# A transformer layer on one core: the ternary FFN weights are made by VectorE in 12 steps instead of by GpSimd, and four smaller moves

## The chip, the cores and the metric

The kernel runs on one core of a Trainium2 chip. The metric is the device time of one execution in microseconds, as the median of the runs: before the change 2163.75 us over 3 runs (2162.11 to 2164.17). PE is TensorE, DVE is VectorE, ACT is ScalarE, POOL is GpSimd, and SP is the engine whose queue issues nearly all DMAs.

## The reference

One layer on x of shape (4, 1024, 256), all in float32 (the norm has no weights):

```python
x = x + attention(layernorm(x), w_qkv, w_out)   # 16 heads of 128, 1024 keys, softmax over all keys
x = x + ffn(layernorm(x), w1, w2, w3)

def quantize(w):                                # ternary: -1, 0 or 1
    return clip(round(w / (mean(abs(w)) + 1e-8)), -1, 1)
def ffn(x, w1, w2, w3):                         # w1, w2: 704 x 256, w3: 256 x 704
    h = sigmoid(x @ quantize(w1).T) * (x @ quantize(w2).T)
    return h @ quantize(w3).T
```

So a weight becomes 1 above a threshold of half the mean magnitude, -1 below its negative, and 0 between.

## The kernel before

**Work and stages.** Every matmul of the attention takes its operands as a high and a low float16 part, and three products of the parts replace one float32 product. The attention is 64 heads (4 batches of 16) of two chunks of 512 queries each, 128 chunks in all. A body holds four chunks, called runs r = 0 to 3 here, and a run has four quarters i = 0 to 3, one score tile of 128 queries by 1024 keys in each. Bodies count 0 to 31: body 0 is written out, 1 to 29 are three hardware loops, and 30 and 31 are written out. The FFN follows the last body.

**A quarter.** PE computes a score tile of the next chunk (L565, two banks `s_ps` in turn), then six of the 24 products of probabilities and values (L581), then a unit of projections for a coming head (L543 for queries and keys, L555 for values) or, in the fourth quarter, the output projection (L593). DVE takes the row maximum (L1163) and its bias (L1165), ACT the exponential (L797) and its high part (L806), POOL the low part (L481, `low`), and SP transposes both parts by DMA into `pT` (L301, L305), in order: the transpose of a low part that is not ready holds every later DMA of that queue. DVE also adds the outputs into `acc` (L1190), which needs `rlm` (L1180), splits the weights of the coming heads (L1110, L1155), makes their scales (L1020, L1025 on two columns) and the layer norms of coming tiles (L985 to L1002, one or two tiles in a body). PE's projection unit in the first quarter of a run reuses the bank that L1190 reads, and waits for it (`acc_a`).

**Order.** Each engine has its own stream, written out by hand; semaphores alone tie the streams together. An instruction that waits holds everything behind it on its engine.

**FFN weights.** SP loads them in four DMAs after the first run of body 0 (`ffn_weights`, L335). DVE waits for the last of them before it clears a padding strip (`pad`, L1126, end of the second run), and ACT sums magnitudes from the third run on (L874). In body 30 DVE makes the thresholds (L1134), and POOL makes the ternary weights in 18 steps (`ternary`, L436), one after each `low` of bodies 30 and 31: six halves of the weights, three passes each (below, above, difference).

**The start.** Eight projection units come before body 0 (`FIRST_UNITS`, L223); after the second, PE spreads the second head's weight maxima over the partitions (`spread_maxima`, L516), a transpose, a wait for DVE, and a small matmul.

Of the kernel before, what the change touches and what calls it, by code (L numbers as in the profile page):

```python
# [30 lines left out]
BODIES_B = BODIES // B  # L31
HI, LO = 0, 1
# [28 lines left out]
def layer(nc, x, w_qkv, w_out, w1t, w2t, w3t, out, rows):  # L61
    ctx = ExitStack()
    with ctx:
# [73 lines left out]
        def col(i):  # L137
            return cst[:, i:i + 1]
# [19 lines left out]
        w1_in, w2_in, w3_in = sem("w1_in"), sem("w2_in"), sem("w3_in")  # L158
# [9 lines left out]
        w_step, w_scaled = sem("w_step"), sem("w_scaled")  # L168
        g_sum = sem("g_sum")
# [9 lines left out]
        tile_step = sem("tile_step")  # L179
# [26 lines left out]
        def rows_of(par, count):  # L206
# [28 lines left out]
        def bodies(engine, body):  # L235
# [19 lines left out]
        def has_v(r, last):  # L255
            return not last or r < 2

# [33 lines left out]
        def _(sp):  # L291
# [43 lines left out]
            def ffn_weights():  # L335
                sp.dma_start(w1_raw, w1t.rearrange("(k p) n -> p k n", p=P)).then_inc(w1_in, 16)
                sp.dma_start(w2_raw, w2t.rearrange("(k p) n -> p k n", p=P)).then_inc(w2_in, 16)
                sp.dma_start(w3_raw[:, 0:FULL, :],
                             w3t[0:FULL * P, :].rearrange("(t p) n -> p t n", p=P)).then_inc(w3_in, 16)
                sp.dma_start(w3_raw[TAIL:P, FULL, :], w3t[FULL * P:F, :]).then_inc(w3_in, 16)  # L340
# [10 lines left out]
            def body(it, norms, first=False, pre=False, last=False):  # L351
                for r in range(BODY):
# [14 lines left out]
                    if pre and r == 0:  # L367
                        sp.wait_ge(max_in[0], 16 * (BODIES - 1))
# [33 lines left out]
                    if first and r == 0:  # L402
                        ffn_weights()
# [13 lines left out]
        def _(gp):  # L417
# [18 lines left out]
            def ternary(m):  # L436

                i, half, part = m // 6, m // 3 % 2, m % 3
                signs, w = ((w1q[:, :, 0:F], w1_raw), (w2q[:, :, :], w2_raw), (w3q[:, :, :], w3_raw))[i]
                n = w.shape[1] // 2  # L440
                z = slice(half * n, half * n + n)
                below = neg16[:, 0:n * w.shape[2]].rearrange("p (a b) -> p a b", a=n)
                if part == 0:
                    if m == 0:
                        gp.wait_ge(thr_set, 1)
                    else:
                        gp.wait_ge(ffn_w, m // 3)
                    nc.gpsimd.tensor_scalar(below, w[:, z, :], col(NTHR + i), None, ALU.is_lt)
                elif part == 1:
                    nc.gpsimd.tensor_scalar(signs[:, z, :], w[:, z, :], col(THR + i), None, ALU.is_gt).then_inc(signs_set, 1)  # L450
                else:
                    gp.wait_ge(signs_set, m // 3 + 1)
                    signs = signs[:, z, :]
                    if i == 1:
                        t = slice(FULL * P, F)
                        nc.gpsimd.tensor_tensor(w1q[:, z, F:FT * P], signs[:, :, t], below[:, :, t], ALU.subtract)
# [962 lines left out]
```

## Time and profile before

| | |
|---|---|
| median of 3 runs | 2163.75 us |
| the profiled execution | 2161.27 us |
| its span, first to last instruction | 2159.4 us |
| busy: PE, DVE, ACT, POOL | 98%, 84%, 74%, 55% |
| granted clock of PE, mean | 0.998 |

The span leaves 1.87 us of the profiled execution outside. The busy share of PE counts matmuls whose ends are modelled; a group of six 512-column matmuls starts 1.295 us after the one before it where nothing waits.

### The profile page before, as it was taken

The numbers are of one execution on the slowest core, as the hardware profiler recorded it, in microseconds if no ns is written. First come the engines' busy times: TensorE is split into PE (matmuls) and PEld (weight loads), VectorE is DVE, ScalarE is ACT, GpSimd is POOL, SyncE is SP. The second block draws the span as 40 slices with busy tenths as digits, with TensorE's granted clock in tenths as the row PEclk, the third lists the DMA queues.
The fourth block names the chain that finished last, engine by engine and source line by source line (L and its number), as shares of the span: only waits on it lengthen the run. The fifth ranks groups of instructions, "written<-read, shape, count | busy, mean of one in ns | idle before, by whom it ended". The sixth has DMA issues, their size and how long they took to land.

```text
span 2159.4 us, 46642 instructions
## 1 busy us (share of the span) xinstructions
PE 2123.4 (98%) x13032; PEld 1146.6 (53%) x13032; DVE 1803.5 (84%) x3946; ACT 1600.0 (74%) x2301; POOL 1191.0 (55%) x635
## 2 busy tenths in 40 slices
PE   6999999999999999999999999999999999999899
PEld 3455555555555555555555555555555555555465
DVE  7788788878988888888888888988888888888876
ACT  5777777777777777777777777777777777777544
POOL 3555555555555555555555556555555555559500
PEclk9999999999999999999999999999999999999999
DMA  6998888888888888888788878888888888788511
GB/s 174 184 164 160 158 156 157 161 152 158 159 166 154 163 161 157 159 161 163 158 158 160 162 156 161 158 165 156 163 157 156 157 156 163 154 162 150 94 40 39
DMA packets 1197470, 328.86 MB, mean 152 GB/s; under 512 B 1120816, under 2 KB 1196912, under 8 KB 1197424
## 3 DMA queue, kind: packets, MB, share of 16 engines
q1 hardware_dynamic: 1193280, 324.11, 78.3%
q10 hardware_dynamic: 4144, 4.19, 0.6%
q8 instruction: 23, 0.38, 0.1%
q14 instruction: 23, 0.19, 0.0%
HBM read 49.28 MB, written 4.26 MB: 25 GB/s over the span
## 4 chain that ended last, share of the span: by engine, by line
PE 92%; DVE 2%; SPq 2%; POOL 2%; issue 1%; DMA 1%; ACT 0%; DVEq 0%; ACTq 0%; POOLq 0%
PE o_ps L581 29%; PE s_ps L565 29%; PE u_ps L543 14%; PE u_ps L555 8%; PE u_ps L593 4%; PE o_ps L593 4%; PE s_ps L638 3%; POOL p_hl L481 1%; PE o_ps L759 1%; PE u_ps L759 1%; SPq L305 1%; SPq L301 1%; DMA rows<-cst 0%; DMA pT<-p_hl 0%; DVE cst L1025 0%
## 5 line engine op out<-in xcount | busy, mean ns | idle before, releaser
L481 POOL TENSOR_TENSOR p_hl<-prob,p_hl 128x1024 f16<-128x1024 f32 x512 | 1090.3, 2129 | 816.0 <-ACT p_hl L806 816.0
L797 ACT ACTIVATE prob<-s_ps,nbias,cst 128x1024 f32<-128x1024 f32 x512 | 616.8, 1205 | 425.6 <-DVE nbias L1165 425.2
L1163 DVE TENSOR_REDUCE mx<-s_ps 128x1 f32<-128x1024 f32 x512 | 625.7, 1222 | 252.6 <-PE s_ps L565 245.4
L565 PE MATMUL s_ps<-kT,qT 128*128 128x512 f16 x3072 | 747.8, 379 | 7.5 <-ACT prob L797 7.2
L581 PE MATMUL o_ps<-pT,v 128*128 128x512 f16 x3072 | 746.3, 379 | 3.4 <-DMA pT<-p_hl 3.4
L806 ACT CAST p_hl<-prob 128x1024 f16<-128x1024 f32 x512 | 535.1, 1045 | 44.1
L581 PEld LDWEIGHTS o_ps<-pT,v 128*128 128x128 f16 x3072 | 300.5, 98 | 367.0 <-issue 5.9
L565 PEld LDWEIGHTS s_ps<-kT,qT 128*128 128x128 f16 x3072 | 295.2, 98 | 314.3 <-ACT prob L797 7.7
L543 PE MATMUL u_ps<-xnT,w_hl 128*128 (+1 forms) x1518 | 369.0, 379 | 5.8 <-DVE acc L1190 4.1
L543 PEld LDWEIGHTS u_ps<-xnT,w_hl 128*128 128x128 f16 x1518 | 146.9, 98 | 187.2 <-issue 6.8
L555 PEld LDWEIGHTS u_ps<-w_hl,xnT 128*128 (+1 forms) x3048 | 180.9, 98 | 30.0
L555 PE MATMUL u_ps<-w_hl,xnT 128*128 128x128 f16 x3048 | 190.9, 219 | 0.0
L1190 DVE SCALAR_TENSOR_TENSOR acc<-u_ps,rlm,acc 128x256 f32 (+1 forms) x256 | 113.2, 491 | 16.4 <-DVE rlm L1180 15.0
L1165 DVE TENSOR_SCALAR nbias<-mx,cst 128x1 f32<-128x1 f32 x512 | 109.5, 214 | 18.1
L1190 DVE SCALAR_TENSOR_TENSOR acc<-o_ps,rlm,acc 128x256 f32 (+1 forms) x256 | 111.7, 478 | 0.0
L593 PE MATMUL u_ps<-wo_hl,o_hl 128*128 128x256 f16 x768 | 104.8, 273 | 0.0
L593 PE MATMUL o_ps<-wo_hl,o_hl 128*128 128x256 f16 x768 | 104.8, 273 | 0.0
L797 ACT ACTIVATION_READ_ACCUMULATOR prob<-s_ps,nbias,cst 128x1 f32 x512 | 97.8, 191 | 0.0
L1110 DVE SCALAR_TENSOR_TENSOR w_hl<-w_raw,cst,w_hl 128x768 f16<-128x768 f32 x63 | 97.0, 1540 | 0.0
L593 PEld LDWEIGHTS u_ps<-wo_hl,o_hl 128*128 128x128 f16 x768 | 75.1, 98 | 36.0 <-issue 0.4
L1145 DVE SCALAR_TENSOR_TENSOR kT<-u_ps,kT 128x512 f16<-128x512 f32 x127 | 87.0, 686 | 8.1 <-ACT kT L784 3.5
L1170 DVE SCALAR_TENSOR_TENSOR o_hl<-o_ps,o_hl 128x512 f16<-128x512 f32 x128 | 87.1, 680 | 1.8 <-ACT o_hl L812 1.8
(125 smaller groups left out, 1628.4 us busy)
## 6 DMA issues: line engine op xcount, KB each, us to landing
w_raw<-w_qkv SPq DMA_DIRECT2D x132, 192.0 KB, 2.8
pT<-p_hl SPq DMA_TRANSPOSE x1024, 3.2
wo_raw<-w_out SPq DMA_DIRECT2D x64, 128.0 KB, 2.8
stage<-rows SPq DMA_DIRECT2D x64, 128.0 KB, 3.7
out<-acc SPq DMA_DIRECT2D x16, 256.0 KB, 2.1
acc<-x ACTq DMA_DIRECT2D x1, 2944.0 KB, 14.1
rows<-cst SPq DMA_DIRECT2D x64, 1.0 KB, 3.4
xnT<-stage SPq DMA_TRANSPOSE x47, 2.4
```

The costliest lines, as they stand in the source:

```text
L481: nc.gpsimd.tensor_tensor(p_hl[:, i, LO, :], prob[:, i, :], p_hl[:, i, HI, :], ALU.subtract).then_inc(p_lo, 1)
L543: last = nc.tensor.matmul(bank[:, :], w_hl[:, par, a, k, which * HD:(which + 1) * HD], xnT[:, b, k, bass.ds(x0 + c * CH, CH)], start=n == ...
L555: last = nc.tensor.matmul(bank[:, j * HD:(j + 1) * HD], xnT[:, b, k, bass.ds(x0 + c * CH + j * P, P)], w_hl[:, par, a, k, 2 * HD:3 * HD], ...
L565: last = nc.tensor.matmul(s_ps[i % 2][:, half * CH:(half + 1) * CH], qT[:, par, a, c * CH + i * P:c * CH + (i + 1) * P], kT[:, par, b, hal ...
L581: mm = nc.tensor.matmul(o_ps[c_par][:, :], v[:, par, a, t * P:(t + 1) * P], pT[:, c_par, b, t, :], start=m == 0, stop=m == len(PV) - 1)
L593: last = nc.tensor.matmul(bank[:, j * D:(j + 1) * D], o_hl[:, a, i * P:(i + 1) * P], wo_hl[:, par, b, :], start=n == 0, stop=n == 2)
L797: nc.scalar.activation(prob[:, i, :], s_ps[i % 2][:, :], ACT.Exp, bias=nbias[:, c:c + 1], scale=col(EXP_SC + head_par), accum_out=rsum[:, ...
L806: nc.scalar.copy(p_hl[:, i, HI, :], prob[:, i, :]).then_inc(p_hi, 1)
L1110: nc.vector.scalar_tensor_tensor(out=w_hl[:, par, LO, :, :], in0=w_raw[:, par, :, :], scalar=col(W_MUL + 2 * par), in1=w_hl[:, par, HI, :, :],
L1163: nc.vector.reduce_max(mx[:, c:c + 1], s_ps[i % 2][:, :], X).then_inc(s_max, 1)
L1165: nc.vector.tensor_scalar(nbias[:, c:c + 1], mx[:, c:c + 1], col(EXP_NSC + head_par), LN_P, ALU.mult, ALU.add).then_inc(s_bias, 1)
L1190: last = nc.vector.scalar_tensor_tensor(out=acc[:, z], in0=bank[:, j * D:(j + 1) * D], scalar=rlm[:, RW * c_mod + t:RW * c_mod + t + 1], i ...
```

## The change

POOL's ternary steps are gone. DVE makes each of the six halves in two steps: `below` by a tensor_scalar, then above-minus-below by a scalar_tensor_tensor with the raw weights and `below` as its inputs. The 12 steps stand one at the end of the second quarter (i = 1) of each run, from run 1 of body 28 to run 0 of body 31; four bodies are written out for it instead of two. The load of the FFN weights is cut into six halves, which SP issues one in every second quarter of body 0, and the magnitudes on ACT start two quarters later, each waiting for its own half; `pad` waits for nothing. The last step of a layer norm is applied on ACT (one activation per tile at the end of quarter 2 of run 2) with a factor that DVE makes on one column. The scales of the coming heads are made column by column. In the start, PE puts the third projection unit between the transpose and the small matmul of the second head's maxima, ACT and DVE evict units five to seven earlier, and PE's first unit of body 0 waits for five evictions instead of six.

```diff
+ENDING = 4
-                       (Q_, 0, 1, o_ps[0]), (V_, 0, 1, o_ps[1]), (K_, 1, 0, u_ps[1]), (K_, 1, 1, u_ps[0]))
+                       (Q_, 0, 1, o_ps[0]), (V_, 0, 1, o_ps[1]), (K_, 1, 0, u_ps[0]), (K_, 1, 1, u_ps[1]))
+        UNITS_AT = ((), (4,), (5, 6), (7,))
...
-            with engine.Fori(TILES - AHEAD, BODIES - 2) as it:
+            with engine.Fori(TILES - AHEAD, BODIES - ENDING) as it:
                 body(it, norms=(False, True))
-            body(BODIES - 2, pre=True, norms=(False, True))
-            body(BODIES - 1, last=True, norms=(False, True))
+            body(BODIES - ENDING, pre=True, norms=(False, True), end=0)
+            for end in range(1, ENDING - 1):
+                body(BODIES - ENDING + end, norms=(False, True), end=end)
+            body(BODIES - 1, last=True, norms=(False, True), end=ENDING - 1)
...
+            def ffn_half(j):
+                if j < 4:
+                    sp.dma_start((w1_raw, w2_raw)[j // 2][:, j % 2, :],
+                                 (w1t, w2t)[j // 2][j % 2 * P:(j % 2 + 1) * P, :]).then_inc(half_in[j], 16)
+                    return
...
+                        if first and (CT * r + i) % 2 == 1 and CT * r + i < 12:
+                            ffn_half((CT * r + i) // 2)
-                    if first and r == 0:
-                        ffn_weights()
...
-                        m = CT * r + i - 5 + (CT * BODY if last else 0)
-                        if (pre or last) and 0 <= m < 18:
-                            ternary(m)
...
                 first_unit(u)
                 if u == 1:
+                    maxima_in_rows(1)
+                if u == 2:
                     spread_maxima(1)
...
                             if first and r == 0:
-                                pe.wait_ge(kq_lo, 6)
+                                pe.wait_ge(kq_lo, 5)
...
+            def normalise(it, norms, first, pre):
+                act.wait_ge(factors_set, it + 1)
...
+                for c, tile in norm_tiles(it, norms):
+                    nc.scalar.activation(xn[:, c, :], acc_t[:, tile, :], ACT.Identity, bias=ln_t[:, c:c + 1],
+                                         scale=ln_y[:, c:c + 1]).then_inc(tile_out, 1)
...
-                        if first and 0 <= CT * r + i - 8 < 6:
-                            magnitude(CT * r + i - 8)
+                        if first and 0 <= CT * r + i - 10 < 6:
+                            magnitude(CT * r + i - 10)
...
+                        if CT * r + i == 10:
+                            normalise(it, norms, first, pre)
...
+            def power_of_two(par):
+                for j in range(2):
+                    last = nc.vector.tensor_scalar(col(W_EXP + 2 * par + j).bitcast(I32),
+                                                   col(W_ALL + 2 * par + j).bitcast(I32), 0x7F800000, None,
+                                                   ALU.bitwise_and)
+                return last
...
-                dve.wait_ge(w3_in, 32)
                 nc.vector.memset(w3_raw[0:TAIL, FULL, :], 0.0).then_inc(pad_set, 1)
...
+            def ternary(m):
+                i, half, part = m // 4, m // 2 % 2, m % 2
+                signs, w = ((w1q[:, :, 0:F], w1_raw), (w2q[:, :, :], w2_raw), (w3q[:, :, :], w3_raw))[i]
...
+                if part == 0:
...
+                    nc.vector.tensor_scalar(below, w[:, z, :], col(NTHR + i), None, ALU.is_lt).then_inc(signs_set, 1)
+                else:
...
+                    nc.vector.scalar_tensor_tensor(out=signs[:, z, :], in0=w, scalar=col(THR + i), in1=below,
+                                                   op0=ALU.is_gt, op1=ALU.subtract).then_inc(ffn_w, 1)
...
-                        last = tile_apply(xn[:, c, :], c, tile)
...
+                    elif m == TILE_STEPS:
+                        for c, _ in tiles:
+                            last = nc.vector.tensor_scalar(ln_t[:, c:c + 1], mv[:, c, 0:1], ln_y[:, c:c + 1], -1.0,
+                                                           ALU.mult, ALU.mult)
+                        last.then_inc(factors_set, 1)
...
+                        q = CT * BODY * end + at - 5 if end is not None else -1
+                        if q >= 0 and q % 4 == 0 and q // 4 < 12:
+                            ternary(q // 4)
-                        if last and at == 12:
+                        if last and at == 10:
                             dve.wait_ge(ffn_w, 6)
```

On DVE, the second quarter of run 2 in body 30, before (L1163 is the row maximum that opens a quarter, L1110 the weight split, L1002 the layer norm's last step):

```order
L1163 TENSOR_REDUCE mx<-s_ps 128x1 [waits s_done]
L1165 TENSOR_SCALAR nbias<-mx,cst 128x1 [waits s_max]
L970 TENSOR_SCALAR ln_t<-ln_t,ln_a 128x1 [waits tile_step]
L1145 SCALAR_TENSOR_TENSOR qT<-u_ps,qT 128x512 [waits kq_hi]
L972 TENSOR_SCALAR ln_y<-ln_y,ln_t 128x1 [waits tile_step]
L1110 SCALAR_TENSOR_TENSOR w_hl<-w_raw,cst,w_hl 128x768 [waits w_high]
L1002 TENSOR_SCALAR xn<-acc,mv,ln_y 128x256 [waits tile_lo,tile_step]
L1163 TENSOR_REDUCE mx<-s_ps 128x1 [waits s_done]
```

The same place of the change (L1201 is the row maximum, L1125 the weight split, L1285 the factor of the layer norm, L1178 the ternary step of the second kind):

```order
L1201 TENSOR_REDUCE mx<-s_ps 128x1 [waits s_done]
L1203 TENSOR_SCALAR nbias<-mx,cst 128x1 [waits s_max]
L980 TENSOR_SCALAR ln_t<-ln_t,ln_a 128x1 [waits tile_step]
L1183 SCALAR_TENSOR_TENSOR qT<-u_ps,qT 128x512 [waits kq_hi]
L982 TENSOR_SCALAR ln_y<-ln_y,ln_t 128x1 [waits tile_step]
L1125 SCALAR_TENSOR_TENSOR w_hl<-w_raw,cst,w_hl 128x768 [waits w_high]
L1285 TENSOR_SCALAR ln_t<-mv,ln_y 128x1 [waits tile_step]
L1178 SCALAR_TENSOR_TENSOR w3q<-stage,cst 128x768 [waits signs_set]
L1201 TENSOR_REDUCE mx<-s_ps 128x1 [waits s_done]
```

A 256-column step has become a one-column step, and a 768-column step stands between it and the next maximum.

On SP, the end of run 0 and the start of run 1 of body 0, before (L301 and L305 are the transposes of a high and a low part, the loads of w1t, w2t and w3t are the FFN weights):

```order
L310 DMA rows<-cst 128x2 [waits w_max,ident_set]
L301 DMA_TRANSPOSE pT<-p_hl 128x8x128 [waits p_hi,ident_set]
L305 DMA_TRANSPOSE pT<-p_hl 128x8x128 [waits p_lo,ident_set]
L313 DMA stage<-rows 128x256 [waits max_out1,ident_set]
L336 DMA stage<-w1t 128x2x704
L337 DMA stage<-w2t 128x2x704
L338 DMA stage<-w3t 128x5x256
L340 DMA stage<-w3t 64x256
L301 DMA_TRANSPOSE pT<-p_hl 128x8x128 [waits p_hi,pv_hi,ident_set]
L305 DMA_TRANSPOSE pT<-p_hl 128x8x128 [waits p_lo,pv_done,ident_set]
```

And in the change (L315 and L319 are the transposes, L352 a half of a weight):

```order
L319 DMA_TRANSPOSE pT<-p_hl 128x8x128 [waits p_lo,ident_set]
L352 DMA stage<-w1t 128x704
L315 DMA_TRANSPOSE pT<-p_hl 128x8x128 [waits p_hi,ident_set]
L319 DMA_TRANSPOSE pT<-p_hl 128x8x128 [waits p_lo,ident_set]
L324 DMA rows<-cst 128x2 [waits w_max,ident_set]
L315 DMA_TRANSPOSE pT<-p_hl 128x8x128 [waits p_hi,ident_set]
L319 DMA_TRANSPOSE pT<-p_hl 128x8x128 [waits p_lo,ident_set]
L327 DMA stage<-rows 128x256 [waits max_out1,ident_set]
L352 DMA stage<-w1t 128x704
L315 DMA_TRANSPOSE pT<-p_hl 128x8x128 [waits p_hi,pv_hi,ident_set]
L319 DMA_TRANSPOSE pT<-p_hl 128x8x128 [waits p_lo,pv_done,ident_set]
```

The four loads in a row have gone; one half stands after each second pair of transposes, the first of them two quarters earlier than the loads stood, the last eight quarters later.

On POOL, runs 1 and 2 of body 31, before (L481 is `low`, L448, L450 and L458 are the three passes of the last half):

```order
L481 TENSOR_TENSOR p_hl<-prob,p_hl 128x1024 [waits p_hi,lo_in0]
L448 TENSOR_SCALAR stage<-stage,cst 128x768 [waits ffn_w]
L481 TENSOR_TENSOR p_hl<-prob,p_hl 128x1024 [waits p_hi,lo_in1]
L450 TENSOR_SCALAR w3q<-stage,cst 128x768
L481 TENSOR_TENSOR p_hl<-prob,p_hl 128x1024 [waits p_hi,lo_in2]
L458 TENSOR_TENSOR w3q<-w3q,stage 128x768 [waits signs_set]
L481 TENSOR_TENSOR p_hl<-prob,p_hl 128x1024 [waits p_hi,lo_in3]
```

And the end of POOL's stream in the change, from the second quarter of run 2 on (L476 is `low`, L462 and L468 split a layer norm's rows):

```order
L476 TENSOR_TENSOR p_hl<-prob,p_hl 128x1024 [waits p_hi,lo_in0]
L476 TENSOR_TENSOR p_hl<-prob,p_hl 128x1024 [waits p_hi,lo_in1]
L476 TENSOR_TENSOR p_hl<-prob,p_hl 128x1024 [waits p_hi,lo_in2]
L476 TENSOR_TENSOR p_hl<-prob,p_hl 128x1024 [waits p_hi,lo_in3]
L462 TENSOR_TENSOR stage<-xn,rl 128x256 [waits tile_in,tile_out]
L468 TENSOR_TENSOR stage<-xn,stage 128x256 [waits tile_hi]
```

Between two `low` nothing is left but the rows of the layer norms.

## Rows read from the trace of the kernel before

**Rows 1.** page, part 1: busy us (share of the span) xinstructions of each engine.

```profile
PE 2123.4 (98%) x13032; PEld 1146.6 (53%) x13032; DVE 1803.5 (84%) x3946; ACT 1600.0 (74%) x2301; POOL 1191.0 (55%) x635
```

**Rows 2.** three stretches: us, busy of PE, PEld, DVE, ACT, POOL, clock, DMA share.

```profile
24.00:110.00 86.00, 79.01 (x487) 40.97 (x485) 66.90 (x138) 67.89 (x103) 49.62 (x26) 1.00 0.90 165
110.00:1940.00 1830.00, 1830.00 (x11273) 982.83 (x11272) 1551.58 (x3438) 1403.09 (x1995) 1056.38 (x558) 1.00 0.83 159
1940.00:2035.00 95.00, 85.33 (x501) 44.53 (x499) 82.14 (x155) 61.08 (x87) 84.31 (x47) 0.96 0.79 144
```

**Rows 3.** waits of PE: releaser, us in total, times, longest.

```profile
PE s_ps L565 <- ACT prob L797: 7.2, 1, 7.2
...
PE u_ps L543 <- DVE acc L1190: 4.1, 4, 2.5
```

**Rows 4.** timeline of PE, end: start, us, operation, [idle before <- releaser].

```profile
2010.72 1.46 PE L581 MATMUL o_ps<-pT,v 128*128 128x512 f16 x6
2019.41 2.74 PE L565 MATMUL s_ps<-kT,qT 128*128 128x512 f16 x6 [7.24 <-ACT prob L797]
```

**Rows 5.** timeline of DVE in the same stretch.

```profile
1976.92 1.97 DVE L1180 TENSOR_SCALAR rlm<-rl,cst 128x5 f32<-128x5 f32 x1
...
2008.76 6.55 DVE L1025 TENSOR_SCALAR cst<-cst 128x2 f32<-128x2 f32 x1
```

**Rows 6.** timeline of POOL in the same stretch.

```profile
2007.32 2.21 POOL L450 TENSOR_SCALAR w3q<-stage,cst 128x768 f16<-128x768 f32 x1
...
2013.17 2.12 POOL L481 TENSOR_TENSOR p_hl<-prob,p_hl 128x1024 f16<-128x1024 f32 x1
```

**Rows 7.** timeline of PE, first 90 us.

```profile
23.11 0.38 PE L522 MATMUL s_ps<-stage,xn 2*128 2x2 f32 x2 [1.92 <-DVE stage L1080]
...
26.39 1.46 PE L565 MATMUL s_ps<-kT,qT 128*128 128x512 f16 x6 [0.16 <-DVE kT L1145]
...
39.84 1.47 PE L543 MATMUL u_ps<-xnT,w_hl 128*128 128x512 f16 x6 [1.35 <-DVE kT L1145]
...
45.70 1.45 PE L581 MATMUL o_ps<-pT,v 128*128 128x512 f16 x6 [0.51 <-DMA pT<-p_hl]
...
72.27 1.47 PE L543 MATMUL u_ps<-xnT,w_hl 128*128 128x512 f16 x6 [2.53 <-DVE acc L1190]
...
80.98 1.46 PE L581 MATMUL o_ps<-pT,v 128*128 128x512 f16 x6 [2.06 <-DMA pT<-p_hl]
```

**Rows 8.** timelines of DVE (L1127) and of SP's queue (L301, L305), first body.

```profile
71.27 0.27 DVE L1127 MEMSET stage<- 64x256 f32 x1 [2.96 <-DMA stage<-w3t]
...
62.95 4.37 SPq L301 DMA_TRANSPOSE pT<-p_hl  x1
67.42 3.38 SPq L305 DMA_TRANSPOSE pT<-p_hl  x1
```

**Rows 9.** single lines: count, duration ns min/median/max, first and last start.

```profile
L1110 DVE SCALAR_TENSOR_TENSOR w_hl<-w_raw,cst,w_hl x63: 1014/1398/1886, 14.5 to 1952.0; 128x768 f16<-128x768 f32 x63
...
L1002 DVE TENSOR_SCALAR xn<-acc,mv,ln_y x47: 400/401/1749, 79.1 to 2021.2; 128x256 f32 x44, 128x256 f32<-128x256 f32 x3
...
L833 ACT ACTIVATE pT<-acc,ln_t,ln_y x5: 584/588/600, 13.4 to 16.5; 128x256 f32<-128x256 f32 x5
```

**Rows 10.** timelines of DVE, POOL and PE in body 29.

```profile
1890.43 0.40 DVE L1002 TENSOR_SCALAR xn<-acc,mv,ln_y 128x256 f32 x1
1890.78 1.23 DVE L1163 TENSOR_REDUCE mx<-s_ps 128x1 f32<-128x1024 f32 x1
...
1897.11 0.88 DVE L1190 SCALAR_TENSOR_TENSOR acc<-u_ps,rlm,acc 128x256 f32 x2
...
1906.38 1.23 DVE L1163 TENSOR_REDUCE mx<-s_ps 128x1 f32<-128x1024 f32 x1 [1.75 <-PE s_ps L565]
...
1890.91 2.13 POOL L481 TENSOR_TENSOR p_hl<-prob,p_hl 128x1024 f16<-128x1024 f32 x1 [1.22 <-ACT p_hl L806]
...
1899.70 1.46 PE L543 MATMUL u_ps<-xnT,w_hl 128*128 128x512 f16 x6
```

More of the change, by code:

```diff
@@ L168, in layer @@
         w_step, w_scaled = sem("w_step"), sem("w_scaled")
+        half_in = [sem(f"half_in{j}") for j in range(6)]
         g_sum = sem("g_sum")
@@ L256, in has_v, with rows_by @@
             return not last or r < 2
+        def rows_by(it, norms):
+            if norms[0]:
+                return it + (it - TB if norms[1] else 0)
+            return it + TILES - AHEAD - TB
         def turned_by(it, norms):
@@ L349, in turn_rows, with body @@
                 sp.dma_start_transpose(out=xnT_all[:, :, bass.ds(place, P)], in_=xn_hl[:, c, :]).then_inc(tile_in, 16)
-            def body(it, norms, first=False, pre=False, last=False):
+            def body(it, norms, first=False, pre=False, last=False, end=None):
                 for r in range(BODY):
@@ L434, in split @@
                     nc.gpsimd.tensor_tensor(hl[:, LO, :, :], raw, hl[:, HI, :, :], ALU.subtract).then_inc(w_split, 1)
[L436 to L456, printed above, removed]
-                        signs, below = signs[:, :, 0:FULL * P], below[:, :, 0:FULL * P]
-                    nc.gpsimd.tensor_tensor(signs, signs, below, ALU.subtract).then_inc(ffn_w, 1)
             def rows_high(it, tiles, norms, first):
                 one = rl[:, CT:CT + 1].broadcast_to([P, D])
-                gp.wait_ge(tile_out, it + 1)
+                gp.wait_ge(tile_out, rows_by(it, norms) + len(tiles))
                 if not first:
@@ L488, in _, with body @@
                 low(i, i, None)
-            def body(it, norms, first=False, pre=False, last=False):
+            def body(it, norms, first=False, pre=False, last=False, end=None):
                 for r in range(BODY):
@@ L643, in hidden_tile, with body @@
                     last.then_inc(done, 1)
-            def body(it, norms, first=False, pre=False, last=False):
+            def body(it, norms, first=False, pre=False, last=False, end=None):
                 for r in range(BODY):
@@ L703, in body @@
                         if i == 1 and has_kq(r, last):
-                            if not (first and r == 0):
+                            if first and r == 0:
+                                pe.wait_ge(kq_lo, 6)
+                            else:
                                 pe.wait_ge(v_lo, g + 2)
@@ L856, in _ @@
             for i in range(CT):
[L857 to L860 removed]
+                for u in UNITS_AT[i]:
+                    first_high(u)
                 exponential(0, i, 0, i, early=True)
@@ L1213, in _, with body @@
                 maximum(0, i, i, 0)
-                if i > 0:
-                    first_low(FIRST_ALONE + i - 1)
+                for u in UNITS_AT[i]:
+                    first_low(u)
                 if i == 1:
                     w_maximum(0, 16 * (KD + KD + 1)).then_inc(w_max, 1)
-            first_low(FIRST_ALONE + CT - 1)
-            def body(it, norms, first=False, pre=False, last=False):
+            def body(it, norms, first=False, pre=False, last=False, end=None):
                 tiles = norm_tiles(it, norms)
@@ L1230, in norm_step @@
                             dve.wait_ge(x_in[2], 16)
+                        else:
+                            dve.wait_ge(tile_out, rows_by(it, norms))
                         if norms[1]:
```

72 lines of the change are left out of this document (40 added, 32 removed).

## The prediction

> **What bounds the kernel now.** I read the page's first part, then the windows of a few stretches, then the list of what PE waited for, then the timelines around those waits. PE is busy for 2123.4 us of the span, 98% [rows 1]. The windows say where the rest is: from 110 to 1940 us PE is busy in 1830.00 of 1830.00 us, while DVE, ACT and POOL are idle for 15, 23 and 42% of it [rows 2]. No edit can gain anything there, and one can only lose. PE idles for 86.00 - 79.01 = 6.99 us between 24 and 110 us, and for 95.00 - 85.33 = 9.67 us between 1940 and 2035 us [rows 2]. The change touches both ends.
>
> **The end, which the change is named for.** One wait is 7.24 us: a score tile at 2019.41 waits for an exponential [rows 3, 4]. Followed back, ACT waited for DVE, and DVE stood in a tensor_scalar on two columns, L1025, from 2008.76 for 6.55 us [rows 5]. POOL ran four operations back to back in that time, the first starting at 2007.32 and the last ending at 2013.17 + 2.12 = 2015.29 [rows 6], and L1025 ends at 2015.31. The same happens at 1976.92, where L1180, otherwise a short operation on five columns, takes 1.97 us [rows 5]; PE's wait for L1190, which needs L1180's result, is 4.1 us over the span in four times, 2.5 of them in the start and the other three here [rows 3]. So this stretch is a DVE operation that gets its turn only in a gap between POOL's operations, and the ternary steps had filled the gaps. The first group after the wait is also slow, 2.74 instead of 1.46 us, 1.28 us more [rows 4]; the granted clock of the stretch is 0.96 against 1.00 before it [rows 2].
>
> The Trainium skill (SBUF — State Buffer, section Who interferes with whom) says that a VectorE instruction with two SBUF inputs, or one that uses both ports, and a GpSimd instruction exclude each other for a whole instruction, whichever came first. The trace agrees at 2008.76, and the rule speaks against this change too: both kinds of ternary step are of that sort, on the engine that was starved.
>
> With POOL's 18 steps gone, only its subtractions of about 2.13 us with gaps between remain, as everywhere before 1940 us, where DVE meets the same subtractions and PE idles for nothing. So I take the 9.67 us and the 1.28 us as gone: -10.95 us. Late next is DVE in run 2 of body 31, where a quarter of PE is only a score tile and a product group, 2 x 1.3 us, against three such groups elsewhere. I put 1.0 us of new waits there. Bounds: 0 as in [rows 2], and two whole POOL operations in front of two maxima, 2 x 2.12 = 4.2 us [rows 6].
>
> **The 12 steps on DVE.** No row shows them. The nearest for the second kind is L1110, the same shape of operation on 768 columns: 1014 ns at the least, 1398 in the median with POOL beside it [rows 9]. For the first kind it is L1002, 401 ns on 256 columns, with a longest of 1749 [rows 9]; scaled by columns 704 give 1.1 us. So a step costs about 1.1 to 1.4 us, or up to about 1.1 + 2.13 us behind a whole POOL operation: 12 x 1.3 = 16 us of DVE's time, of which the layer norms, now on ACT, give a little back. What matters is whether PE sees it.
>
> - The six steps of the first kind fall into runs 1 and 3. There the second quarter leaves DVE idle for 1.75 us before the next maximum (at 1906.38 in body 29) [rows 10], so they fit.
> - The six of the second kind fall into runs 0 and 2, behind the weight split. In run 2 of body 29 DVE has no gap there: L1002 ends at 1890.83, the next maximum starts at 1890.78 [rows 10]. The step takes the place of those 0.4 us and makes DVE late by about 1.0 + 0.2 - 0.4 = 0.8 us. Behind it wait two maxima and then L1190, done at 1897.11 + 0.88 = 1897.99; PE needs its bank at 1899.70 [rows 10]. The cushion is 1.7 us, so 0.8 us late costs nothing.
>
> I take 0 us for the 12 steps; the first rival has the price without the cushion.
>
> **The start.** Five waits of PE matter [rows 7].
>
> - At 23.11 PE waits 1.92 us for DVE between the two parts of the second head's maxima. The third unit, six matmuls of some 1.3 us, now stands there, and the first score tile needs its eviction. Without it behind the wait only the small matmul and the fourth unit are left, and the tile can start at about 23.11 + 0.38 + 1.3 = 24.8 instead of 26.39, 1.6 us earlier. The waits of 1.35 us at 39.84, for units six and seven, go with the new order of evictions, but what ends last then is the wait for transposes at 45.70, fed by ACT, POOL and SP. Their chain moves by the 1.6 us and a little for the eviction: I take 2.0 us, bounds 1.0 and 3.5 (both waits, 1.92 and 1.35, and some).
> - At 72.27 PE waits 2.53 us for L1190. DVE had stood 2.96 us in front of `pad`, until the FFN weights were in [rows 8]. That wait is gone: 2.53 us.
> - At 80.98 PE waits 2.06 us for transposes. SP's queue shows why: the two transposes issued behind the four weight loads took 4.37 and 3.38 us to issue [rows 8]. With halves between the transposes: 2.06 us.
> - The halves still have to come through the same queue, with DMA at 90% of its engines' time in this stretch [rows 2]. The first stands ahead of transposes that PE needs in run 1. I take 0.5 us, bounds 0 and the 2.06 us that the four loads cost.
>
> Sum of the start: -2.0 - 2.53 - 2.06 + 0.5 = -6.1 us.
>
> **Beside other work.** Each layer norm's last step moves to ACT as one activation of 588 ns [rows 9], 47 of them, 27.6 us. ACT is idle for 427 of 1830 us [rows 2], and with two score banks an exponential may come late by a part of a quarter before PE sees it: 0 us, bounds 0 and 27.6. On DVE, four one-column operations stand for two on two columns in every second run, and the 256-column step goes: 0 us.
>
> **Sum.** -10.95 + 1.0 - 6.1 = -16.0 us. The profiled execution took 2161.27 us, so 2145.2; against the median of the runs, 2163.75 us, it is **2147.7 us**, 0.7% less. By itself this likeliest case reaches from 2143.5 (no new waits at the end, 2.5 to 3.5 us from the units) to 2152.
>
> **Rivals.**
>
> - POOL gets in first. POOL's subtraction starts at 1890.91 in run 2 [rows 10], only some 0.3 us after the ternary step would. If it is the other way round, the step ends at 1890.91 + 2.13 + 1.0 = 1894.0 instead of at 1890.8, 3.2 us late, 1.5 us beyond the cushion. Six times that is 9 us: 2156.7 us. For it: L1110 has taken up to 1886 ns [rows 9]. Against: the order is the same in each body, and in body 29 DVE has the lead. By the Trainium skill's rule above it is the start alone that decides, which is what this rival turns on.
> - The halves collide with the first transposes. Then the 2.06 us stay and the gain of the units is lost in the same queue: 2.53 us are left at the start, 2151.2 us. For it: DMA at 90% [rows 2]. Against: one half is a quarter of the 1.4 MB of w1 and w2, which alone moved within that stretch.
> - Slower: ACT's new activations end up in front of the exponentials that PE waits for. All of them exposed is 47 x 588 ns = 27.6 us, 2175.3 us; from 58% exposed (16.0 of 27.6) the kernel gets slower. For it: nothing on PE's side has any room, 1830.00 of 1830.00 us [rows 2], so each exposed one counts in full. Against: ACT's idle share and the two score banks.
> - The end does not gain, since another wait takes the place: only the start's 6.1 us, 2157.7 us. For it: the last body's quarters are shorter than DVE's and ACT's work in them. Against: the 6.55 us match POOL's four operations to 0.02 us.
>
> **Chances.** Forecast 0.62, POOL first 0.12, halves 0.17, no gain at the end 0.05, slower 0.04. From 2143.5 to 2156 the range takes in the forecast, the halves and the cheaper half of the first rival. What a measurement here can tell from no change is about 0.2%, 4.3 us: all cases but the slower one lie below 2159.4; leaving some for a mixture of losses, faster 0.92, within it 0.04, slower 0.04.
>
> **What would show it.** In the profile after: no DVE operation of one to five columns over about 2.2 us; the ternary steps 1.0 to 1.5 us long, up to 3.2 where they meet POOL; PE at 100% from about 100 us to the last body, the four last ones included; PE's idle time between body 30 and the FFN 1 to 2 us instead of 9.67, with the clock at 1.00; the first score tile at about 24.8 us; the waits of 2.53 and 2.06 us gone. A wait of PE for L1190's successor in runs 1 and 3 of the last bodies would show the first rival, a wait for transposes before 90 us the second, and gaps of PE in the loops the third.

## The result

The changed kernel takes 2150.03 us (median of 4 runs, 2149.12 to 2151.07), the kernel before 2163.96 us beside it (4 runs): a ratio of 0.9935, 95% interval 0.9922 to 0.9947. It is faster, by 13.9 us where 16.0 were forecast. The total lies in the range, 2.3 us above the forecast of 2147.7; its two terms, the end and the start, do not fare alike.

The page of the changed kernel, first part, answers to [rows 1], and the windows to [rows 2] (us, busy of PE, PEld, DVE, ACT, POOL, clock, DMA share, GB/s):

```profile
PE 2122.2 (99%) x13032; PEld 1147.6 (53%) x13032; DVE 1768.7 (82%) x4088; ACT 1620.5 (75%) x2348; POOL 1158.8 (54%) x615
```

```profile
24.00:110.00 86.00, 81.59 (x478) 41.58 (x476) 67.40 (x143) 70.50 (x108) 51.95 (x27) 0.98 0.89 167
110.00:1780.00 1670.00, 1668.43 (x10270) 896.56 (x10269) 1391.00 (x3257) 1297.10 (x1859) 964.69 (x512) 1.00 0.84 159
1780.00:1930.00 150.00, 150.00 (x934) 81.15 (x933) 127.59 (x286) 115.48 (x167) 85.91 (x43) 1.00 0.89 162
1930.00:2024.00 94.00, 92.31 (x559) 49.24 (x558) 78.82 (x182) 68.89 (x98) 55.21 (x29) 1.00 0.90 159
```

The window of the last bodies stood at 85.33 of 95.00 us and a clock of 0.96; it now stands at 92.31 of 94.00 and 1.00. The window from 1780 to 1930 us holds eight of the twelve ternary steps, and PE has no idle time there at all; the other four end by 1982.3 us, and PE's first wait after 1780 us is at 2009.36. The first window has gained less: 4.41 us idle instead of 6.99, with a clock of 0.98 instead of 1.00. And there is a new loss of 1.57 us after 110 us, where before there was none.

PE's timeline at the end, all its waits between 1780 and 2024 us, which answers to [rows 4] (start, us, operation, [idle before <- releaser]):

```profile
2009.36 1.46 PE L577 MATMUL o_ps<-pT,v 128*128 128x512 f16 x6 [0.40 <-DMA pT<-p_hl]
2020.31 0.82 PE L589 MATMUL u_ps<-wo_hl,o_hl 128*128 128x256 f16 x6 [1.28 <-DVE o_hl L1208]
```

The wait of 7.24 us and its slow group are gone, and 1.68 us stand in their place. PE's timeline of the start, which answers to [rows 7]:

```profile
22.45 0.38 PE L517 MATMUL s_ps<-stage,xn 2*128 2x2 f32 x2 [0.48 <-DVE stage L1095]
...
24.11 1.46 PE L561 MATMUL s_ps<-kT,qT 128*128 128x512 f16 x6
...
44.16 2.72 PE L577 MATMUL o_ps<-pT,v 128*128 128x512 f16 x6 [2.68 <-DMA pT<-p_hl]
46.67 1.94 PE L551 MATMUL u_ps<-w_hl,xnT 128*128 128x128 f16 x24
...
109.05 1.46 PE L577 MATMUL o_ps<-pT,v 128*128 128x512 f16 x6 [0.88 <-DMA pT<-p_hl]
...
126.38 1.46 PE L577 MATMUL o_ps<-pT,v 128*128 128x512 f16 x6 [1.57 <-DMA pT<-p_hl]
```

The first score tile comes 2.3 us sooner, the waits of 1.35 and 2.53 us are gone, and 0.40 is left of the 2.06 (at 76.28). But the wait for the first transposed probabilities, 0.51 us at 45.70 before [rows 7], has grown to 2.68 at 44.16, with two slow groups behind it (2.72 and 1.94 us, where 1.45 and 1.50 stood). Waits of 0.38, 0.88 and 1.57 us for later ones, down to 126 us, are new.

The ternary steps on DVE have no row before. Three of their groups from 1780 to 2030 us follow (busy us, mean ns); a step of the first kind lasts 0.58 to 0.75 us, one of the second 0.87 to 1.22, against the 1.1 to 1.4 us that were forecast:

```profile
L1169 DVE TENSOR_SCALAR stage<-stage,cst 128x704 f16<-128x704 f32 x4 | 2.6, 650 | 0.0
L1178 DVE SCALAR_TENSOR_TENSOR w3q<-stage,cst 128x768 f16<-128x768 f32 x2 | 2.2, 1109 | 0.0
L1178 DVE SCALAR_TENSOR_TENSOR w1q<-stage,cst 128x704 f16<-128x704 f32 x2 | 1.9, 936 | 0.0
```

### The profile page after: what moved, and what is told of

Its sections match the earlier page's. It is cut to its first block, busy times and chain, and to the rows that moved or that the text cites. A ratio compares the mean times of both kernels' runs of the same rounds, so it can differ in the third digit from the quotient of the medians.

```text
span 2147.7 us, 46488 instructions
## 1 busy us (share of the span) xinstructions
PE 2122.2 (99%) x13032; PEld 1147.6 (53%) x13032; DVE 1768.7 (82%) x4088; ACT 1620.5 (75%) x2348; POOL 1158.8 (54%) x615
## 4 chain that ended last, share of the span: by engine, by line
PE 94%; DVE 2%; SPq 1%; DMA 1%; ACT 1%; issue 1%; DVEq 0%; ACTq 0%
PE o_ps L577 30%; PE s_ps L561 30%; PE u_ps L539 15%; PE u_ps L551 8%; PE u_ps L589 4%; PE o_ps L589 4%; PE s_ps L636 3%; PE o_ps L759 1%; PE u_ps L759 1%; SPq L315 0%; SPq L319 0%; DMA pT<-p_hl 0%; ACT prob L797 0%; DVE stage L1404 0%; DMA stage<-w3t 0%
## 5 line engine op out<-in xcount | busy, mean ns | idle before, releaser
L476 POOL TENSOR_TENSOR p_hl<-prob,p_hl 128x1024 f16<-128x1024 f32 x512 | 1090.5, 2130 | 838.8 <-ACT p_hl L806 838.8
L1201 DVE TENSOR_REDUCE mx<-s_ps 128x1 f32<-128x1024 f32 x512 | 626.0, 1223 | 274.3 <-PE s_ps L561 268.1
L1125 DVE SCALAR_TENSOR_TENSOR w_hl<-w_raw,cst,w_hl 128x768 f16<-128x768 f32 x63 | 90.0, 1428 | 0.0
L1188 DVE SCALAR_TENSOR_TENSOR v<-u_ps,v 128x512 f16<-128x512 f32 x127 | 86.7, 683 | 2.4 <-ACT v L788 1.1
```

Source lines behind the costliest of these rows:

```text
L476: nc.gpsimd.tensor_tensor(p_hl[:, i, LO, :], prob[:, i, :], p_hl[:, i, HI, :], ALU.subtract).then_inc(p_lo, 1)
L1125: nc.vector.scalar_tensor_tensor(out=w_hl[:, par, LO, :, :], in0=w_raw[:, par, :, :], scalar=col(W_MUL + 2 * par), in1=w_hl[:, par, HI, :, :],
L1201: nc.vector.reduce_max(mx[:, c:c + 1], s_ps[i % 2][:, :], X).then_inc(s_max, 1)
```

## Experiments

Two theories stood against each other. The forecast's: end -10, start -6. The other: the end has all the gain, and the loads of the FFN weights, cut up or not, take the start's gain back through the queue of transfers. Ratios are to the kernel before on the same chip; between chips that kernel's median stood from 2163.1 to 2165.0 us.

### The two ends apart

The first kernel is the changed one with its start undone (units, maxima, loads, magnitudes, pad); the second is the kernel before with the start's edits alone.

```diff
-                for u in UNITS_AT[i]:
-                    first_high(u)
+                if i > 0:
+                    first_high(FIRST_ALONE + i - 1)
...
-                        if first and (CT * r + i) % 2 == 1 and CT * r + i < 12:
-                            ffn_half((CT * r + i) // 2)
...
+                    if first and r == 0:
+                        ffn_weights()
```

> The changed kernel with its whole start put back as it was (order of the first units, where the maxima are spread, the FFN weights' load in one piece, their magnitudes and the pad); the ternary steps stay on VectorE and the one-column operations stay. Theory A (the end gives what its waits said, 11.7 of waits and slow clock less 1.3 of new waits, about 10.4 us): 2153.6 us, ratio about 0.995. Theory B (the end gives less than its row, because POOL or the normalisations get late elsewhere): above 2156. If the start were worth the 6.1 us that the forecast gave it, this kernel would stand 6.1 above the changed one, at 2156; if it is worth the 1.3 that the trace of the changed kernel still shows by 133 us, at about 2151.5.

Measured: 2151.98 us (2151.52 to 2152.99), ratio 0.9944 [0.9931, 0.9958].

> The kernel before with the start of the changed one alone (units, maxima, halves of the FFN weights, magnitudes, pad); the ternary weights are made by POOL as before. Forecast: 2164.0 - 6.1 = 2157.9 us. Theory Q (the transfers that the halves put among the transposes of body 0 and 1 give most of it back): 2164.0 - 1.3 to 3.5 = 2160.5 to 2162.7. If the two parts add up, this gain and that of the kernel with the end alone together make 13.9 us.

Measured: 2163.1 us (2159.78 to 2165.12), ratio 0.9995 [0.9986, 1.0004].

The end alone is worth 12.1 us (9.1 to 14.9), the forecast's 9.95 among them. The start alone is worth 1.1 us, at most 3.0: the 6.1 us are excluded. The traces agree. The 33rd score tile starts at 149.91 us in the kernel before and at 148.51 and 148.76 in the two traced executions of the changed kernel (the second is that of the control further down), 1.4 and 1.2 us sooner. PE's waits in the start-only kernel show where they went; with the new order of units and the halves it idles in front of the transposes in five places of the first 130 us, of which two:

```profile
45.20 1.46 PE L593 MATMUL o_ps<-pT,v 128*128 128x512 f16 x6 [2.67 <-DMA pT<-p_hl]
...
110.33 1.46 PE L593 MATMUL o_ps<-pT,v 128*128 128x512 f16 x6 [1.21 <-DMA pT<-p_hl]
```

### The load moved out of the start

The halves, their magnitudes, the sum and the pad move from body 0 to body 26, quarter for quarter.

```diff
+            body(BODIES - LOADING, norms=(False, True), load=True)   # LOADING = 6
...
-                        if first and (CT * r + i) % 2 == 1 and CT * r + i < 12:
+                        if load and (CT * r + i) % 2 == 1 and CT * r + i < 12:
                             ffn_half((CT * r + i) // 2)
```

> The changed kernel with the six halves of the FFN weights, their magnitudes, the sum and the pad moved from body 0 to body 26, two bodies ahead of the first ternary step, by the same quarters; the loop runs over two bodies fewer, which are written out instead. Theory Q (the halves cost the start its gain through the queue of transfers): the 4.2 us of lead at the start of body 1 stays and grows by the waits for pT of 0.4 to 2.7 us that go, against nothing lost in body 26, where SyncE's queue carries less: 2145 to 2147. Rival R1 (the later waits for pT come from the loads of the next tiles, or of weights, not from the halves): 2149 to 2151, no change. Rival R2 (the halves cost as much in body 26 as in body 0): also 2150, but with waits for pT at about 1750 us in the trace and none at 44 us.

Measured: 2146.32 us (2145.44 to 2147.43), ratio 0.9917 [0.9904, 0.9931]. The changed kernel and the late load then ran on one chip:

> The changed kernel itself, on the chip of the three kernels below, so that they are compared with it directly: 2150 us, ratio 0.9935 to the kernel before.

Measured: 2150.43 us (2148.76 to 2151.89), ratio 0.9939 [0.9925, 0.9952].

> The kernel with the FFN weights loaded in body 26, on the chip of the changed kernel. In separate comparisons it stood at 0.9917 and the changed kernel at 0.9935 of the kernel before, with intervals that overlap. If the early load costs what the waits for pT of the first 130 us say (about 3 us of idle time between 48 and 150 us), it stands 3 to 4 us under the changed kernel; if it was the chip, within 1 us.

Measured: 2146.62 us (2146.02 to 2146.89), ratio 0.9921 [0.9907, 0.9934]. The late load is 3.8 us faster than the changed kernel, and the two sets of runs do not overlap. It is faster than both kernels. The windows of this pair show how (same columns), first the changed kernel, then the late load:

```profile
50.00:100.00 50.00, 47.96 (x293) 25.21 (x292) 40.37 (x96) 39.61 (x62) 27.19 (x15) 1.00 1.03 182
100.00:150.00 50.00, 47.65 (x292) 25.23 (x291) 40.43 (x92) 39.35 (x58) 25.56 (x12) 1.00 1.01 171
1500.00:1780.00 280.00, 280.00 (x1726) 150.52 (x1724) 231.21 (x522) 216.93 (x311) 159.27 (x82) 1.00 0.84 158
```

```profile
50.00:100.00 50.00, 50.00 (x305) 26.56 (x304) 41.14 (x98) 38.28 (x56) 26.99 (x15) 1.00 0.89 156
100.00:150.00 50.00, 50.00 (x305) 26.60 (x304) 40.69 (x94) 38.66 (x56) 28.52 (x14) 1.00 0.98 166
1500.00:1780.00 280.00, 280.00 (x1726) 150.55 (x1725) 228.53 (x521) 220.95 (x323) 159.58 (x82) 1.00 0.89 167
```

With the load in the start the DMA share stands at 1.03 and 1.01 and PE idles for 2.04 + 2.35 = 4.4 us. Without it PE idles for nothing from 50 us on. In body 26 the same bytes raise the share from 0.84 to 0.89, and PE stays at 280.00 of 280.00. No run issued the loads from another queue, so it is not shown whether the transposes are late for the order in SP's queue or for the load of the DMA engines.

### Which edit of the start is worth what

Three kernels: the late load with the old units, the changed kernel with the load in one piece, and the changed kernel with the old units.

> The kernel with the FFN weights loaded in body 26 (2146.3 us), with the order of the first units and the place of the maxima put back as before. Forecast: the units are worth 2.0 us, so 2148.3. Theory T (the units bring the first scores 2.3 us sooner, but TensorE then stands 2.7 to 2.8 us before the first product with pT instead of 0.5, and the next groups run at the lower clock): 2146 to 2147, no change. If the units cost something: below 2146.

Measured: 2147.62 us (2147.43 to 2148.39), ratio 0.9919 [0.9905, 0.9933], against 0.9917 and 0.9921 with the new units. The ratios show no difference, but each interval is some 3 us wide on either side, and this kernel ran on another chip; the medians differ by 1.0 and 1.3 us. So neither 0 nor the forecast's 2.0 is excluded.

> The changed kernel with the FFN weights loaded in one piece at the end of the first row of body 0, their magnitudes and the pad as before; the new order of units stays. With the old units this is the kernel with the end alone, 2152.0 us. Forecast: the halves take away the wait of 2.53 on the pad and that of 2.06 on pT for 0.5, so this kernel stands 4.1 us above the changed one, at 2154. Theory Q (the halves are no cheaper than one piece, they only spread the same delay): 2150 to 2152.

Measured: 2149.99 us (2148.19 to 2150.48), ratio 0.9927 [0.9914, 0.9941]. The forecast's 2154 is out; in one piece the load is no dearer than in halves. Its windows, to be read beside those of the changed kernel above:

```profile
50.00:100.00 50.00, 46.02 (x277) 23.59 (x276) 39.01 (x86) 39.95 (x63) 25.70 (x15) 1.00 0.98 183
100.00:150.00 50.00, 49.77 (x309) 26.95 (x307) 41.65 (x101) 39.02 (x56) 27.25 (x13) 1.00 0.99 170
```

PE idles for 3.98 + 0.23 = 4.2 us, about as long as with the halves, only in other places: 3.0 of it is one wait for DVE's addition into `acc`, behind `pad`, which the halves take away.

> The changed kernel with the order of the first units and the place of the maxima as before, the halves kept in body 0. Forecast: 2.0 us slower than the changed kernel. Theory T (the sooner first scores are given back at the wait for pT): no difference, within 0.7 us, as between the two kernels with the late load (2146.3 and 2147.6, on two chips whose kernel before stood 1.65 us apart).

Measured: 2152.22 us (2150.58 to 2154.09), ratio 0.9947 [0.9934, 0.9961], 1.8 us above the changed kernel on the same chip. This is near the 2.0 that the forecast gave the units and outside the 0.7 of the other theory, though the runs of the two overlap by a little. In its traced execution this kernel also ran at the lower clock behind the wait of 1.80 us at 22.88: the next two groups took 1.92 and 2.74 us instead of 1.47 and 1.50, 1.7 us more, so the difference may hold some of that.

So the load in the start costs 3.8 us in halves, by two sets of runs on one chip, and by PE's idle time some 4 us in one piece as well. What the units give is less clear: 1.8 us in one pair, nothing by the ratios of the other, and 2.0 by the medians of the two kernels with the load in one piece (2151.98 and 2149.99), again on different chips. A possible reason lies in the clock. These are the first products with `pT` in the changed kernel's second traced execution, then in the late load's second, and then in the late load with the old units:

```profile
44.74 1.45 PE L577 MATMUL o_ps<-pT,v 128*128 128x512 f16 x6 [2.57 <-DMA pT<-p_hl]
```

```profile
44.53 2.69 PE L581 MATMUL o_ps<-pT,v 128*128 128x512 f16 x6 [2.61 <-DMA pT<-p_hl]
```

```profile
46.40 1.46 PE L575 MATMUL o_ps<-pT,v 128*128 128x512 f16 x6 [1.23 <-DMA pT<-p_hl]
```

The units bring PE to that wait sooner, and it idles there for 2.6 us instead of 1.2. Where the group behind it then runs slow, as in the second row, the granted clock from 24 to 50 us is 0.93 and the units' gain is lost. Of the runs without a profile only the mean granted clock is on record. Of the ten runs of the late load, three at 0.999 took 2146.77 to 2147.43 us and seven at 1.000 took 2145.44 to 2146.62; with the old units the four at 1.000 took 2147.43 to 2147.84. That fits a gain of a bit over 1 us, most of which goes where the clock falls; but the two kernels ran on different chips, so it is a reading and not shown.

### One-column operations alone, and their undoing

The kernel before, ternary work on POOL, with three short operations of DVE made one column at a time: the mask, the inverse (the one that stood 6.55 us) and `rlm` on five columns, which the change leaves as it was. And the changed kernel with the mask and the inverse on two columns again.

```diff
-    return nc.vector.tensor_scalar(cst[:, z_inv], cst[:, z_exp], 2.0 ** -60, 1.0 / W_SCALE, ALU.max, ALU.mult)
+    for j in range(2):
+        last = nc.vector.tensor_scalar(col(z_inv.start + j), col(z_exp.start + j), 2.0 ** -60, 1.0 / W_SCALE,
+                                       ALU.max, ALU.mult)
```

> The kernel before with three operations of VectorE made one column at a time (the exponents' mask, the inverses and the two-column product that stood at 6.55 us beside a POOL operation); the ternary weights stay on POOL. Theory S (the 6.55 us is VectorE's two-column operation held up while POOL works, and that alone makes the waits of the end): the long operation is gone and the waits at 2010.72 and 2019.41 shrink by most of their 9.7 us: 2154 to 2157. Rival L (POOL with the ternary weights is simply late in the last bodies, and the long operation covers a lateness that another operation then shows): 2161 to 2164, with a wait of 5 us or more still in the last 150 us.

Measured: 2157.68 us (2155.47 to 2160.99), ratio 0.9975 [0.9966, 0.9984].

> The changed kernel with the exponents' mask and the inverse scale made on two columns at once again, as in the kernel before; the ternary steps stay on VectorE. The one-column edit on the kernel before gave 5.7 of the 11.4 us. Theory P (a two-column operation is held until POOL stops, and only POOL's unbroken run of ternary and low-part operations made that 6.55 us): with POOL free of the ternary work there are gaps, the operation is held for at most one low part of 2.1 us, and the time is 2150 to 2151.5. Rival (any POOL work beside it holds it long enough, and the one-column edit is needed by itself): 2154 to 2157, with an operation of 4 us or more on VectorE in the last bodies.

Measured: 2149.2 us (2148.07 to 2151.45), ratio 0.9926 [0.9913, 0.994].

Of the two theories on the first, each holds in part, and the time lies between theirs: no wait of 5 us is left, but shorter ones are. POOL's run of ternary steps and subtractions is as unbroken as in [rows 6], up to 2017 us, and in the middle of it DVE's operations last a fifth of a microsecond; this is DVE in that kernel where it had stood 6.55 us [rows 5]:

```profile
2008.85 0.20 DVE L1028 TENSOR_SCALAR cst<-cst 128x1 f32<-128x1 f32 x2
2008.97 0.20 DVE L973 TENSOR_SCALAR ln_y<-ln_y,ln_t 128x1 f32<-128x1 f32 x1
2009.10 0.16 DVE L1183 RECIPROCAL rl<-rsum 128x4 f32<-128x4 f32 x1
```

What is left are waits for late low parts, on PE in the same kernel:

```profile
2000.49 2.68 PE L581 MATMUL o_ps<-pT,v 128*128 128x512 f16 x6 [2.30 <-DMA pT<-p_hl]
...
2016.49 1.46 PE L581 MATMUL o_ps<-pT,v 128*128 128x512 f16 x6 [1.16 <-DMA pT<-p_hl]
```

Ahead of the first, POOL's subtraction, in its unbroken run, ends at 1997.44 + 2.12 = 1999.56, and SP's transpose of that low part starts at 1999.64. So the three one-column edits alone give 5.4 us by the ratio, where the change of the end gives 12.1. The kernel also loses something in the loops that the change does not lose: from the 65th to the 441st score tile it takes 1467.91 us against 1466.41 in the kernel before and 1466.40 in the changed one, 1.5 us, in steps of 0.1 us. That it is `rlm` made column by column (0.70 instead of 0.23 us) is likely, as the change leaves that one alone, but not shown. In the changed kernel the one-column mask and inverse give nothing: with POOL's gaps back, the two-column ones are not held for long (0.53 us in the mean for the mask), and the end is as good with them.

### How much room a ternary step has

Each ternary operation of the changed kernel is issued four times, then twice, one after the other (the edit of the second kind, fourfold; the first kind likewise).

```diff
+    for c in range(3):
+        nc.vector.scalar_tensor_tensor(out=signs[:, z, :], in0=w, ..., op0=ALU.is_gt, op1=ALU.subtract).then_inc(again, 1)
+        dve.wait_ge(again, 3 * m + c + 1)
     nc.vector.scalar_tensor_tensor(out=signs[:, z, :], in0=w, ...).then_inc(ffn_w, 1)
```

> The changed kernel with every ternary operation of VectorE issued four times (the 704-column ones of 0.65 and 0.93 us, and their like; the tail of 64 columns is not repeated). Each of the 12 steps adds three times its duration, 2.0 us for a comparison and 2.8 to 3.3 us for the other kind. Forecast's theory (a cushion of about 1.7 us in the quarter hides a step, and what is beyond it reaches TensorE): 0.3 us late in six steps and 1.3 in the other six, 9.6 us in all: about 2160 us, with waits in the stretch from 1780 to 2000 us that the changed kernel does not have. Rival (VectorE has far more room, because its idle 20 us in 150 are within reach of every quarter): 2150 to 2152. Rival (a step already costs something that the trace does not show): above 2165.

Measured: 2189.06 us (2188.81 to 2189.27), ratio 1.0109 [1.0094, 1.0125]: 37 us above the changed kernel by the ratios, 39 by the medians.

> The changed kernel with every ternary operation of VectorE issued twice, each repetition after the end of the one before. Read from the fourfold kernel: a comparison step that lasted 3.6 us longer made TensorE wait 0.8 + 0.4 us, so 2.4 us were hidden, and a step of the other kind that lasted 4.8 us longer made it wait 3.6 us, so 1.3 us were hidden. Doubled, the comparison adds 0.6 to 0.75 us and the other kind 0.95 to 1.6 us (VectorE stretched beside POOL): all of the first and nearly all of the second are hidden: 0 to 2 us above the changed kernel. Rival (no room is left beside a single step, and the fourfold kernel loses in proportion, 25 us for three repetitions): 8 us above it.

Measured: 2157.28 us (2155.55 to 2158.14), ratio 0.997 [0.9959, 0.9981]: 6.9 us above it. Both expectations missed, for one reason, which the rows of the doubled kernel show (DVE, POOL, and PE behind them):

```profile
1826.01 0.93 DVE L1183 SCALAR_TENSOR_TENSOR w1q<-stage,cst 128x704 f16<-128x704 f32 x1
1826.98 2.70 DVE L1186 SCALAR_TENSOR_TENSOR w1q<-stage,cst 128x704 f16<-128x704 f32 x1
1829.61 1.21 DVE L1209 TENSOR_REDUCE mx<-s_ps 128x1 f32<-128x1024 f32 x1
...
1826.69 2.24 POOL L477 TENSOR_TENSOR p_hl<-prob,p_hl 128x1024 f16<-128x1024 f32 x1 [1.55 <-ACT p_hl L807]
...
1832.36 0.82 PE L590 MATMUL u_ps<-wo_hl,o_hl 128*128 128x256 f16 x6 [0.73 <-DVE qT L1191]
1836.72 1.47 PE L540 MATMUL u_ps<-xnT,w_hl 128*128 128x512 f16 x6 [0.30 <-DVE acc L1236]
```

and in the changed kernel the single step:

```profile
1826.54 0.93 DVE L1178 SCALAR_TENSOR_TENSOR w1q<-stage,cst 128x704 f16<-128x704 f32 x1
...
1827.22 2.24 POOL L476 TENSOR_TENSOR p_hl<-prob,p_hl 128x1024 f16<-128x1024 f32 x1 [1.55 <-ACT p_hl L806]
```

The same operation lasts 0.93 us when it begins 0.68 us ahead of POOL's subtraction, and 2.70 us when it begins 0.29 us behind it. The Trainium skill (SBUF — State Buffer, section Who interferes with whom) says that between a VectorE instruction with two SBUF inputs and a GpSimd one that reads SBUF the order of issue decides who blocks; these rows agree. Behind the single step the maximum would start at 1826.01 + 0.85 = 1826.86; it starts at 1829.61, 2.75 us late, and PE waits 0.73 + 0.30 = 1.03 us. So 1.7 us are hidden, as much as the cushion that the prediction read from [rows 10], though at another place: PE waits first, and longer, at the output projection (0.73), and only then for the addition into `acc` (0.30). The row names `qT` for the first, but that was done 0.6 us before; what ends right before it is `o_hl`, which DVE makes next (1831.58 + 0.68 = 1832.26). Five of the six steps of that kind make PE wait, 5.33 us of the 6.9. In the fourfold kernel all twelve do, 25.7 us, and the granted clock falls to 0.95 from 1780 to 1930 us and to 0.96 up to 2024: an estimated 7.5 + 3.8 us more, 37.0 in all.

## The prediction, step by step

- **What bounds the end** was right. The end alone gives 12.1 us (9.1 to 14.9) where 9.95 were forecast, so the sum holds within its interval. The traces account for 9.6 of it: the window's idle time falls from 9.67 to 1.69 us, and the groups at 2019.41 and, behind it, at 2021.94 (1.84 instead of 1.46) were slow by 1.28 + 0.38. The new waits came to 1.68 instead of 1.0. The 0.40 is where forecast, in the shorter quarters of the last body, but for transposes; the 1.28 is behind them, where DVE's split of an output weight (L1193, 0.48 us in the median) lasted 2.22 us from 2017.39 on beside a POOL subtraction of 2.12 from 2017.20 on. The end of the kernel before also varies: in the traced execution with the start's edits alone PE waits there for 2.00 us more, at 2032.29 for `w3q`. The rival without a gain at the end is out.
- **A DVE operation that gets its turn only in POOL's gaps** was right, but it was half of the matter. With it taken away and POOL as busy as before, 5.4 us are won. PE still idles for 3.51 us from 1940 to 2035 us, for late low parts, with 1.22 + 0.50 us of slow groups behind, which the prediction did not separate. The exclusion at 2008.76 is as the prediction quotes it, but not "whichever came first": L1025 stood from 2008.76 on, and three POOL operations that started later, the first at 2009.49, went ahead of it.
- **Twelve steps for 0 us** was right, and so was the size of the cushion, 1.7 us; its path was not, as PE waits at the output projection before it waits for L1190. The steps were sized too long (1.1 to 1.4 against 0.65 to 1.11 us). The rival "POOL gets in first" did not come, but its mechanism is real: five of the doubled steps meet it, and pay about 1.1 us each where it put 1.5.
- **The start, -6.1 us,** is the step that failed. Its first term, 2.0 us for the units, is 1.8 in one comparison and between 0 and 1.3 in another. The new limit, the transposes, was named, but not that PE would idle longer in front of them: the first product with `pT` came only 1.54 and 0.96 us sooner in the two traced executions (44.16 and 44.74 against 45.70), and in the first the slow groups behind it took that back. The terms of 2.53 and 2.06 us less 0.5 for the halves, -4.1 together, came to nearly nothing. From the 13th score tile to the 33rd the kernel before takes 149.91 - 50.92 = 98.99 us and the changed one 148.51 - 51.04 = 97.47 and 148.76 - 49.96 = 98.80: 1.5 and 0.2 us less. The wait of 2.53 did go and that of 2.06 shrank, but waits for `pT` over the next 50 us took their place. The 0.5 was mis-sized. The row it rested on, [rows 2], has a DMA share of 0.90 from 24 to 110 us, which is an average. The kernel before in the middle of it (us, busy of PE, clock, DMA share, GB/s; the share adds up the packets' time and can pass 1):

```profile
50.00:100.00 50.00, 45.11 (x274) 1.00 1.05 188
```

  That share holds the load itself; without it the late load's two windows show 0.89 and 0.98. There was little slack into which pieces could go.
- **Halves collide with the first transposes,** the rival at 2151.2 us and 0.17, comes nearer than the forecast: its time is 1.2 us above the measured one. Its mechanism holds for the waits from 76 to 126 us, which go with the halves. The wait at 44 us is not theirs: with the late load it is 2.61 us long. Its argument against, that w1 and w2 alone moved in that stretch, misread the rows: `pad` waited until 71.27 for w3 [rows 8], through the same queue.
- **ACT's layer norms for 0 us** held: with 150.00 of 150.00 us after 1780 and the window from 150 to 1780 us full too, none is seen by PE.

That the total came out near the forecast is partly luck, two errors of opposite sign: the start gave some 4 to 5 us less than its sum, and the end about 2 us more, though the latter lies within its interval. One bound does not follow from its own terms: 1.0 us at the end and 0.5 to 1.5 from the units, off 2147.7, make 2145.2 to 2146.2 and not 2143.5.

## What to carry to other kernels

A transfer that delays the critical queue was not made cheaper here by cutting it into pieces while the DMA engines had little slack; read the DMA share of that very stretch, and move the load to one that has room. When an engine stands still in a short operation while another works beside it, look at whether the other leaves gaps, and place long operations so that they begin ahead of its work, not behind. Where a wait is removed, ask how long the engine will then idle at the next one: the gain may come back there as a longer wait and a lower clock.

## What was not expected of the hardware

- A held operation is seen in the rows behind it too. In the kernel before, a one-column operation (L973) at 2008.83 has 6.49 us and a reciprocal (L1178) at 2008.95 has 6.37, both ending with the held one; in the kernel with one-column operations the same two, unchanged, take 0.20 and 0.16. Only the first of these rows names the operation that is held.
- A one-column operation of DVE ran in 0.20 us amid POOL's unbroken work, where the two-column one at the same place had waited 6.55.
- PE's clock did not follow the length of a wait alone: behind the wait for the first `pT`, the next groups ran slow, at once or from within the first on, after 2.61, 2.62, 2.68, 2.81 and 2.82 us of idling, and at full speed after 2.45, 2.57, 2.62 and 2.67, in kernels where PE has the same work ahead of it.
